# Attention in a vision tower: where the output projection's sixteen tiles of rows stand, and which PSUM banks they use

### What does this kernel compute?

```python
q, k, v = split_heads(q), split_heads(k), split_heads(v)   # 4 x 16 heads x 512 x 16
att = einsum('bhqd,bhkd->bhqk', q, k) * hd ** -0.5
att = where(causal == 0, big_neg, att)                     # not in the third one
att = softmax(att, axis=-1)
x = einsum('bhqk,bhkd->bhqd', att, v)
x = x.transpose(0, 2, 1, 3).reshape(b, n, d)
x = x @ W_proj                                             # the output rows: 2048 x 256
```

### What does the change do?

All sixteen tiles stand behind the last unit, on TensorE and on ScalarE. Tile n is written to the first 256 columns of `at0` or `at1`, by turns, so tile n waits for the copy of tile n - 2. The waits that kept `yp` apart from the transposed maxima are gone.

```diff
-    LAG = 8
...
-        yp = my[:, 0, :]
...
                 def turn_maxima(b, hg):
...
-                    if u - 2 - LAG >= 0:
-                        pe.wait_ge(y_copied, u - 1 - LAG)
...
                         if ahead:
                             first_pass(*ahead, k)
-                    out_rows(NG * b + hg - LAG)
 
                 def out_rows(n):
-                    if n < 0:
-                        return
                     b = n // TB
                     if n % TB == 0:
                         pe.wait_ge(ao_scaled, NG * (b + 1))
-                    pe.wait_ge(mt_ready, min(n + LAG + 2, U))
-                    if n:
-                        pe.wait_ge(y_copied, n)
+                    if n >= 2:
+                        pe.wait_ge(y_copied, n - 1)
                     for g in range(NG):
-                        mm = pe.matmul(yp, AO[:, g, n * P:(n + 1) * P], wo[:, g, :],
+                        mm = pe.matmul(at[n % 2][:, 0:D], AO[:, g, n * P:(n + 1) * P], wo[:, g, :],
                                        start=(g == 0), stop=(g == NG - 1))
                     mm.then_inc(y_mm, 1)
...
                 units(pe, turn)
-                for n in range(U - LAG, U):
+                pe.wait_ge(a_max, NA * U)
+                for n in range(U):
                     out_rows(n)
...
-                        if i == 1:
-                            take_out(u - 1 - LAG)
...
                 def take_out(n):
-                    if n < 0:
-                        return
                     act.wait_ge(y_mm, n + 1)
-                    act.activation(Y[:, n, :], yp, ACT.Copy).then_inc(y_copied, 1)
+                    act.activation(Y[:, n, :], at[n % 2][:, 0:D], ACT.Copy).then_inc(y_copied, 1)
...
                 copy_out(U - 1)
-                for n in range(U - 1 - LAG, U):
+                for n in range(U):
                     take_out(n)
```

### What did one profiled run look like?

The page is one execution under the profiler, slowest core; times in us unless marked ns, Lnnn a source line. Parts: engine busy times, 40 slices in busy tenths (PEclk is TensorE's granted clock), DMA queues, the critical chain, the costliest instruction groups (busy, mean ns, idle before and its releaser), DMA issues. The chain is left out here.

```text
span 4469.3 us, 53446 instructions
## 1 busy us (share of the span) xinstructions
PE 3573.0 (80%) x15202; PEld 2110.2 (47%) x15203; DVE 2434.9 (54%) x6744; ACT 1358.8 (30%) x3064; POOL 1330.0 (30%) x2223
## 2 busy tenths in 40 slices
PE   7788888888789789998697596788599579488767
PEld 5255555555644445555344264322244345266545
DVE  0599999999267611112476223587577411377232
ACT  2333333333225411111354111465335312211222
POOL 0288888888221200000212102111122110276000
PEclk9788888888889989999799698799799889799879
DMA  2323333232033110000331501321132120100000
GB/s 95 100 65 73 76 76 71 64 75 57 10 108 91 37 43 21 21 0 2 111 90 39 181 28 35 99 72 45 34 110 89 57 107 21 39 0 1 21 21 19
DMA packets 124155, 257.38 MB, mean 58 GB/s; under 512 B 18195, under 2 KB 82069, under 8 KB 119317
## 3 DMA queue, kind: packets, MB, share of 16 engines
q1 hardware_dynamic: 102980, 216.96, 17.7%
q10 hardware_dynamic: 17874, 29.40, 1.8%
q0 software_dynamic: 3072, 8.39, 0.6%
HBM read 211.19 MB, written 42.73 MB: 57 GB/s over the span
## 5 line engine op out<-in xcount | busy, mean ns | idle before, releaser
L1307 DVE TENSOR_REDUCE at_MX<-at_at 128x1 f32<-128x512 f32 (+3 forms) x784 | 466.6, 648 | 170.1 <-PE at_at L1098 120.1
L1248 ACT ACTIVATE at_EX<-at_bt 128x512 f32<-128x512 f32 (+1 forms) x784 | 424.6, 571 | 343.2 <-PE at_bt L1119 230.8
L597 PEld LDWEIGHTS cell_so<-cell_SQ,cell_ident 128*128 128x128 f32 x2048 | 428.2, 221 | 136.5 <-issue 111.5
L609 PE MATMUL cell_kb<-KN,cell_sel 128*128 128x512 f32 x512 | 345.2, 763 | 182.4 <-DVE cell_T L640 177.6
L597 PE MATMUL cell_so<-cell_SQ,cell_ident 128*128 128x128 f32 x2048 | 479.3, 396 | 5.5 <-POOL cell_SQ L709 5.5
L687 ACT ACTIVATE cell_S<-cell_T 128x128 f32<-128x128 f32 x1024 | 284.3, 278 | 643.9 <-DVE cell_T L647 641.5
L718 POOL TENSOR_TENSOR cell_BS<-cell_S,BT 128x128 f32<-128x128 f32 x1024 | 415.8, 406 | 178.2 <-ACT cell_S L687 117.7
L1573 PE MATMUL ex_first<-XT,ex_w 128*128 x896 | 406.5, 597 | 24.4 <-DMA ex_w<-in_e_w 14.4
L219 POOL TENSOR_TENSOR Y<-H,Y 128x1024 f32<-128x1024 f32 x33 | 87.1, 2667 | 962.5 <-POOLq L1539 827.5
L1111 PE MATMUL at_bt<-at_QS,at_KS 99*128 99x512 bf16 (+3 forms) x1024 | 289.1, 330 | 68.9 <-ACT at_EX L1248 59.9
L1094 PE MATMUL at_at<-at_KS,at_QS 96*128 96x512 bf16 (+3 forms) x1024 | 287.3, 336 | 35.3 <-DVE at_V L1358 16.2
(11 more groups left out here) (343 smaller groups left out, 5587.3 us busy)
## 6 DMA issues: line engine op xcount, KB each, us to landing
cell_QB<-queries SPq DMA_DIRECT2D x64, 512.0 KB, 7.7
Y<-queries SPq DMA_DIRECT2D x64, 512.0 KB
sp_w<-in_e_w ACTq DMA_DIRECT2D x28, 1024.0 KB, 8.5
at_F<-share SPq DMA_DIRECT2D x64, 256.0 KB
split_q<-at_parts SPq DMA_DIRECT2D x96, 128.0 KB
split_k<-at_parts SPq DMA_DIRECT2D x96, 128.0 KB
at_QS<-split_q SPq DMA_DIRECT2D x64, 192.0 KB
at_KS<-split_k SPq DMA_DIRECT2D x64, 192.0 KB
```

Of the source, the lines that this page charges most:

```text
L597: mm = pe.matmul(so3, ident[:], SQ[(i - 1) % 2][:, :, :, j], start=(j == 0), stop=(j == HD - 1))
L609: pe.matmul(kb[g % 4][:], sel[i % 2][:], KN[:, 2 * pp:2 * pp + 2, :], start=True, stop=True).then_inc(kb_ready, 1)
L1248: act.activation(EX[kt][:, heads[0]:heads[-1] + 1, :], src[:, :, 0:T - q0[kt]], ACT.Exp, scale=AD ** -0.5).then_inc(b_exp, 1)
L1307: dve.tensor_reduce(MX[hg % 2][:, qt, heads[0]:heads[-1] + 1], at[(NA * (NG * b + hg) + i) % 4][:, 0:len(heads) * n] .rearrange("p (h k) - ...
```

### What were the times without the change?

| what | value |
|---|---|
| median of three runs | 4466.15 us |
| the profiled execution | 4471.32 us, span 4469.3 us |
| TensorE busy over the span | 3573.0 us (80%) |
| VectorE, ScalarE, GpSimd busy over the span | 54%, 30%, 30% |
| causal units without output tiles, window 3330 to 3420 us | TensorE busy 83.01 us, VectorE 72.92 us, ScalarE 53.04 us of 90; granted clock 1.00 |
| non-causal units with output tiles, window 3030 to 3110 us | TensorE busy 69.71 us, VectorE 60.25 us of 80; granted clock 1.00 |
| end of the non-causal stage, window 3110 to 3180 us | TensorE busy 49.66 us of 70; granted clock 0.87 |
| start to start of output tiles in the tail of the fourth stage | 2.53 us (3510.51 to 3513.04) |
| last scaling of `AO` by GpSimd in that stage | starts at 3506.66, takes 1.26 us |

### What was predicted before the run?

The prediction took TensorE's program order to bound the attention units. Units save 13.5 us a stage, the tail grows by 2.7, so 10.8 us a stage, 43 us in four: from 4466 to 4423 us, range 4411 to 4438.

### Did it help?

The edit saved 0.91% of the run time.

| | before | after |
|---|---|---|
| median of six runs each, one chip | 4468.38 us | 4428.84 us (4421.74 to 4430.50) |
| ratio, 95% interval | | 0.9909 [0.9896, 0.9922] |
| span of the profiled execution | 4469.3 us | 4427.4 us |
| TensorE busy | 3573.0 us | 3553.0 us |

A forecast was written before the change was run, and what follows sets the result against it.

The forecast's parts named there:

- Seven intervals of 1.93 us, 13.5 us a stage: In the attention units: eight tiles leave, the eighth only changes sides, so seven intervals shrink, saving 13.5 us in each stage.
- TensorE sets the pace of the units: Inside the units of four attention stages TensorE's program order sets the pace; busy 83.0 of 90 us around causal units.
- What fills the 1.93 us: Tile in a causal unit: own loads 1.59 us; the rest is queue refill and ScalarE's copy between exponentials.
- 1.63 us a tile in the tail, 26.9 us in all: After the last unit: sixteen tiles at TensorE's rate, 26.1 us, plus 0.8 us for last matmul's end and copy.
- The wait for the last scaling disappears: In the tail: the first twelve tiles take 19.6 us, longer than the 14.1 us until the last scaling ends.
- The clock as the way to a slower end: Clock halves in the last units; tiles at half rate add about 26 us a stage, ending at 4527; slower: 0.02.
- The sum: Over four attention stages: 13.5 us saved minus 2.7 us tail growth, 10.8 us a stage, 43 us in all.

### Why was the prediction right, and where its sizes were off?

A unit is one step of the attention loop (one sequence and four heads, sixteen in a stage); a tile is 128 output rows, four float32 matmuls and a copy by ScalarE; the tail is what follows the last unit.

**The main cause.** An output tile stood in the program order of the engine that sets the pace of the units. Taking it out brought the causal units from 12.86 to 10.92 us. With only the waits, two small bf16 matmuls in the tile's place and ScalarE's copy put back, they took 11.19 us, so 1.67 of 1.94 us were TensorE's float32 matmuls. At the end of the stage the moved tiles cost less, for two reasons that act together. Two banks bring a tile to 1.73 us there; with the move made but one bank for all tiles, the kernel took 4474.2 us, against 4468.4 us before and 4428.8 us with both. And the earlier tiles stand where TensorE had waited for the last scaling; with the banks changed but eight tiles left in the units, TensorE reached that wait sooner, waited 5.42 us, ran the first tile behind it at a granted clock of 0.53, and the kernel took 4467.7 us, no gain. With that wait filled with twelve matmuls whose result nobody reads it took 4459.4 us. So each half alone is worth nothing (the banks some 9 us once the wait is filled), and both together 39.5 us.

**Seven intervals of 1.93 us, 13.5 us a stage: right where the clock was full.** The forecast counted seven shorter units in each stage. The trace has 13.35 and 13.34 us in the first two stages (137.42 to 124.07 us and 137.43 to 124.09 us from the first scaling to the last unit's end). In the fourth it has 11.31 us, because the changed kernel's last two units ran at 0.80. The third stage's 12.55 us are the net of two disturbances. Up to the last units the kernels took 164.12 and 159.12 us, a saving of 5.0 us where five intervals of 1.92 would give 9.6; there the changed kernel ran at 0.96 and the kernel before at 1.00. Its last two units took 30.86 us at 0.78 before and 23.31 us at 1.00 after, a saving of 7.55 us where two tiles would give 3.9. The step that counted seven and not eight tiles, since the eighth stands behind the last exponentials either way, holds too.

**TensorE sets the pace of the units: right.** The forecast read the pace from 3330 to 3420 us of the kernel before, where TensorE is busy for 83.0 of 90 us, as causal units without output tiles. That stretch holds one tile, which starts at 3407.4; from 3356.35 to 3400.04, where there is none, TensorE is busy for 40.19 of 43.69 us, the same 92%.

**What fills the 1.93 us: half right.** The forecast put what exceeds the tile's own loads (1.59 us) down to the refill of TensorE's queue and to ScalarE's copy. The kernel with waits, two bf16 matmuls and copy put back pays 0.27 us for all of them, and 1.67 us go with the float32 matmuls. How the 0.27 us split was not measured, and no run shows the refill by itself.

**1.63 us a tile in the tail, 26.9 us in all: too small.** This is the term that was mis-sized. The forecast gave 1.63 us as an estimate without working it out; it lies near the 1.59 us that the eight weight loads of one tile span, and a row of loads ends before the last matmul has streamed (1.59 against 1.99 us in the same tile's rows). The distance between starts of unbroken tiles is 1.727 us (fifteen in 25.90 us), the tail 28.3 us, and in the fourth stage it grew from 24.2 us by 4.1 us, not by 2.7. Over four stages the tails are 5.7 us longer than forecast, more than the whole distance between the forecast saving of 43 us and the measured 39.5.

**The wait for the last scaling disappears: right.** Tile 12, the first that needs the last scaling, starts 12 x 1.73 = 20.7 us into the tail, the scaling ends 13.9 us into it, and TensorE works 27.9 us without a pause.

**The clock as the way to a slower end: it did not come about where it was feared.** The fear was that the sixteen tiles would run at half the clock and the kernel end at 4527 us. They run at a granted clock of 1.00 and at 1.73 us each in all four stages. Outside the tails the clock did dip, to 0.80 in the last two units of the fourth stage (16.90 us, where the kernel with all tiles moved but one bank took 14.66 us at 1.00). In the first stage it was the other way round: 14.65 us at 1.00 in the changed kernel, 16.90 us at 0.80 in that one. The kernel before had such a dip as well, to 0.78 in the last two units of the third stage. So this is not shown to be a price of the change; whether such dips come more often without tiles in the units stays open.

**The sum.** Undisturbed, a causal stage gains 13.35 - 4.1 = 9.2 us; the first one did, 9.10 us. Four such stages would give 37 us by this estimate, where the forecast had 43. The two traces show 35.9 us in the four stages and 6.0 us elsewhere, in code that did not change. The six runs of the changed kernel alone spread over 8.8 us, so that rest is not put down to anything. What the measured 39.5 us lie above 37, and so nearer to the forecast, its terms have not earned: that part is luck.

### What carries over to other kernels?

Read the price of a piece of work from the spacing of the loop around it, with and without the piece, and its rate in a dense row from start to start, never from the span of its weight loads. Work taken from the loop of the bounding engine to the end of a stage paid off here only because the end had room: a second bank that hides the copy, and a wait that the work could fill. Look for both before moving. When a faster piece ends in a longer wait for another engine, the wait can charge the next piece through the clock, as the wait of 5.42 us did.

### What did the hardware show that was not expected?

TensorE's clock after a wait. Where TensorE had waited 2.09 us for the last scaling (fourth stage before), the next tile's copy came 2.03 us after its start, as at the full clock. Behind a wait of 5.42 us (two banks, eight tiles left in the units) it came after 3.75 us at a granted clock of 0.53, close to the lower of the two levels, 1.2 of 2.4 GHz. In that kernel the waits were 5.06 to 5.42 us, and the first tile was slow in all four stages. With the wait filled with matmuls the copy came after 2.03 us again. The length of the wait does not decide alone: in the kernel before, a wait of 2.23 us in the second stage was followed by a tile of 3.43 us, where 1.99 us is usual, and one of 2.48 us in the third stage by a tile of 1.99 us. In every slow case the tiles from the third on were at full speed.

Under the same program the clock dips at other places from one execution to the next. The last two units of the fourth stage took 14.66 us at 1.00 and 16.90 us at 0.80; non-causal units without output tiles took 15.46 us or up to 16.39 us. Units with tiles dip too: in the kernel with two banks and eight tiles left in the units, non-causal ones took 17.38 us, or 17.90 and 18.49.

The Trainium skill, "TensorE: Matmul & The Clock Gate", Part 1, says that the array's clock is either 1.2 or 2.4 GHz (with fewer than three cores of a die at dense matmuls), by how busy the engine has lately been, and that the number of slow matmuls differs between runs of one kernel. The traces agree: 0.53 over the slow tile is close to the lower level, and the dips move between executions of the same unit program.
